# Rounding with one addition, seven tiles turned by DMA transposes, and a new order of all five programs

## What was changed

- A rounded value is made by one addition. For a block with exponent e, the constant M is 1.5 times a power of two so large that bf16 keeps just the wanted bits of `v/16 + M`. M comes from the upper half of the block maximum, on GpSimd for weights and hidden tiles and on VectorE for the normalised rows.
- For weights and normalised rows a second step subtracts M again. For hidden tiles M stays in: the 64 pairs of block constants are appended as a 17th chunk of 128 columns, and `wpT` gets a 17th chunk with the negated sums of each half block of `w_proj`, made by 16 products with a banded matrix. Each `proj` has 17 products in place of 16.
- Hidden tiles 0 to 6 are turned by `dma_start_transpose` on the queue of SyncE, 128 x 2176 bf16 at a time, in place of TensorE transposes and ScalarE copies. Tile 7 keeps the old way.
- The order of all five programs is new; `hqT` has 3 places instead of 4, 18 filler products of TensorE are gone (6 stay beside the 24 at the start), the keys are written in one piece, and their centring and the masking of scores move from GpSimd to VectorE.

```diff
-                nc.vector.tensor_scalar(q_inv[:, i % 2, 0:n].bitcast(I32), top.bitcast(I32), EXP_BITS, EXP_BITS,
-                                        ALU.bitwise_and, ALU.bitwise_xor).then_inc(q_scale, 1)
...
-                nc.vector.tensor_tensor(q_val[:, i % 2, cols].rearrange(shape, j=BLK // 2, w=2),
-                                        q_num[:, i % 2, cols].rearrange(shape, j=BLK // 2, w=2), pair, ALU.mult)\
-                    .then_inc(q_done, 1)
+            def hid_max(n):
+                dve.wait_ge(staged, 2 * n + 2)
+                nc.vector.tensor_reduce(h_top[:, n % 2, :], hid[n % HID_RING].rearrange("p (b j) -> p b j", j=BLK), AX.X, ALU.max,
+                                        apply_absolute_value=True).then_inc(h_max, 1)
+            def hid_out(n):
+                dve.wait_ge(h_scale, n + 1)
+                for h in (0, 1) if n == LAST else (None,):
+                    b = slice(0, BLOCKS) if h is None else slice(h * HB, (h + 1) * HB)
+                    mid = h_val[:, n % H_RING, WIDE:].rearrange("p (b w) -> p b w", w=2)[:, b, 0:1]
+                    nc.vector.scalar_tensor_tensor(
+                        out=h_val[:, n % H_RING, b.start * BLK:b.stop * BLK].rearrange("p (b j) -> p b j", j=BLK),
+                        in0=hid[n % HID_RING].rearrange("p (b j) -> p b j", j=BLK)[:, b, :], scalar=SHRINK,
+                        in1=mid.broadcast_to([P, b.stop - b.start, BLK]), op0=ALU.mult, op1=ALU.add).then_inc(h_done, 1)
...
+            def h_scales(n):
+                need(pool, h_done, n - 1)
+                if n >= H_RING:
+                    if n - H_RING < FLIPPED:
+                        pool.wait_ge(flipped[n - H_RING], 16)
+                pool.wait_ge(h_max, n + 1)
+                upper = h_top[:, n % 2, :].bitcast(I16).rearrange("p (b h) -> p b h", h=2)[:, :, 1]
+                nc.gpsimd.tensor_scalar(h_pow[:, n % 2, :], upper, FLOOR, WHOLE, ALU.add, ALU.add).then_inc(h_power, 1)
...
+            def flip(n):
+                sp.wait_ge(h_done, n + 1)
+                need(sp, proj_done, n - HQT_RING + 1)
+                sp.dma_start_transpose(hqT[:, n % HQT_RING, :, :], h_val[:, n % H_RING, :]).then_inc(flipped[n], 16)
...
+            def block_sums(*quarters):
+                for u in quarters:
+                    pe.wait_ge(turned_out, UNIT["wp", u, 1] + 1)
...
+                    for c in range(u * KC, (u + 1) * KC):
+                        mm = nc.tensor.matmul(proj_banks[1][:, :], bands[:, 120 - 8 * c:248 - 8 * c], wpT[:, c, :],
+                                              start=(c == 0), stop=(c == HC - 1))
...
+                    if T < FLIPPED:
+                        pe.wait_ge(flipped[T], 16)
...
-            warm(KEEP_WARM[0])
```

More of the change, by code:

```diff
@@ L29 @@
 HALF = WIDE // 2
+BLOCKS = WIDE // BLK
+HB = HALF // BLK
 TURNS = HALF // P
 W_RING = 3
-HQT_RING = 4
+Q_RING = 2
+H_RING = 2
+HQT_RING = 3
 HID_RING = 4
@@ L35 @@
 M_BITS = 3
-EXP_BITS = 0x7F800000
 EXP_BITS_HI = 0x7F80
+MIDDLE_HI = 0x0040
+STEP = 1 << 7
+FLOOR = 0.5 - STEP // 2
+WHOLE = float(1 << 30)
+SHRINK = 2.0 ** -4
 LEAST = 2.0 ** -126
 MASKED = -3.0e38
-CONSTS = (-0.5, LN_EPS, -1.0)
-UNSCALE = 2.0 ** (-2 * M_BITS)
+CONSTS = (-0.5, -1.0)
+UNSCALE = 1.0 / (SHRINK * SHRINK)
 ATTN_SCALE = 1.0 / float(np.sqrt(np.float32(E)))
 PART_ROWS = (0, 64, 96)
[L46 to L61, removed]
+QUANT = [
+    ("wfc", 0), ("wfc", 1), ("wfc", 2), ("wfc", 3), ("x", 0), ("wp", 0), ("x", 1), ("wp", 1), ("x", 2),
+    ("wp", 2), ("wp", 3), ("x", 3),
+]
@@ new lines @@
+PLACE = {job: i for i, job in enumerate(QUANT)}
+W_JOBS = [job for job in QUANT if job[0] != "x"]
+PARTED = 1
+TURNS_OF = {"wfc": 2, "wp": 2, "x": 1}
+LAST = ALL_TILES - 1
+UNITS = [
+    ("wfc", 0, 0), ("wfc", 0, 1), ("wfc", 1, 0), ("wfc", 1, 1), ("wfc", 2, 0), ("wfc", 2, 1), ("wfc", 3, 0),
+    ("wfc", 3, 1), ("x", 0, 0), ("wp", 0, 0), ("x", 1, 0), ("wp", 0, 1), ("wp", 1, 0), ("wp", 1, 1),
+    ("x", 2, 0), ("wp", 2, 0), ("wp", 2, 1), ("wp", 3, 0), ("wp", 3, 1), ("x", 3, 0), ("hid", 7, 0),
+    ("hid", 7, 1), ("hid", 7, 2),
+]
@@ L62 @@
+UNIT = {unit: k for k, unit in enumerate(UNITS)}
+FLIPPED = ALL_TILES - 1
+JOBS = [
+    ("k", 0), ("k", 1), ("k", 2), ("xT0", 0), ("k", 3), ("xT0", 1), ("key_bias", 0), ("xT0", 2), ("keys", 0),
+    ("v", 0), ("key_mean", 0), ("xT0", 3), ("v", 1), ("v", 2), ("v", 3), ("xT1", 0), ("xT1", 1), ("xT1", 2),
+    ("xT1", 3),
+]
 JOB = {job: j for j, job in enumerate(JOBS)}
 JOB_BANKS = 4
[L65 to L78, removed]
@@ L189, in xattn_ffn @@
         w_loaded = [sem(f"w_loaded{i}") for i in range(W_RING)]
-        parts_loaded = [[*(sem(f"part_loaded{n}_{r}") for r in range(WIDE // E - 1)), w_loaded[n]] for n in range(W_RING)]
-        x_ahead = sem("x_ahead")
+        part_loaded = [*(sem(f"part_loaded{r}") for r in range(WIDE // E - 1)), w_loaded[0]]
         x_loaded = [sem(f"x_loaded{g}") for g in range(GROUPS)]
@@ L263, in _ @@
[L263 to L271, removed]
@@ L272, in _ @@
-            for T in range(ALL_TILES):
+                    sp.wait_ge(q_added, PLACE[W_JOBS[n - W_RING]] + 1)
+                sp.dma_start(w_in[:, n % W_RING, :].rearrange("p (r k) -> p r k", k=E),
+                             (wfc_g if kind == "wfc" else wp_g)[u]).then_inc(w_loaded[n % W_RING], 16)
+            def load_rows(g):
+                sp.dma_start(xin[g][:, :, :], x_g[g]).then_inc(x_loaded[g], 16)
+                sp.dma_start(mask_in[g][:, :], mask_g[g]).then_inc(mask_loaded[g], 16)
@@ new lines, in last_stores @@
+            def last_stores():
+                for s in stored:
+                    sp.wait_ge(s, 16 * (ALL_TILES // 2))
+            load_part(0)
+            load_part(1)
+            load("wk")
+            load("ctx")
+            load("columns")
+            load_part(2)
+            load_rows(0)
+            load_part(3)
+            load("wq")
+            load("wv")
+            load_weights(1)
+            load_rows(1)
+            load("bias")
+            load("bo")
+            load_weights(2)
@@ L279, in _, with w_scale @@
+            load("wo")
+            load_weights(3)
+            load("bfc")
+            for n in range(4, 7):
+                load_weights(n)
+            flip(0)
+            load_weights(7)
+            flip(1)
+            store(0)
+            flip(2)
+            store(1)
+            flip(3)
+            flip(4)
+            store(2)
+            flip(5)
+            flip(6)
+            for n in range(3, 8):
+                store(n)
+            last_stores()
         @block.gpsimd
         def _(pool):
+            def w_scale(*job):
+                i, w = PLACE[job], W_JOBS.index(job)
+                slot = i % Q_RING
+                pool.wait_ge(w_max, w + 1)
+                upper = q_top[:, slot, :].bitcast(I16).rearrange("p (b h) -> p b h", h=2)[:, :, 1]
+                nc.gpsimd.tensor_scalar(q_pow[:, slot, :], upper, FLOOR, WHOLE, ALU.add, ALU.add).then_inc(q_power, 1)
+                pool.wait_ge(q_power, w + 1)
+                nc.gpsimd.tensor_scalar(q_mid[:, slot, :, :].bitcast(I16), spread(q_pow[:, slot, :], 2), WHOLE + STEP,
+                                        WHOLE - STEP // 2, ALU.max, ALU.subtract).then_inc(q_scale, 1)
@@ L370, in _ @@
+            rstd_2(0)
+            rstd_2(1)
+            rstd_1(1)
+            w_scale("wp", 0)
+            alive(1)
+            w_scale("wp", 1)
+            h_scales(0)
+            rstd_2(2)
+            rest_of_bias(1)
+            h_scales(1)
+            w_scale("wp", 2)
+            w_scale("wp", 3)
+            rstd_2(3)
+            for n in range(2, 8):
+                h_scales(n)
         @block.scalar
@@ L390, in job_away, with turn_away @@
                 o.then_inc(job_out, 1)
-            def turn_away(job):
-                kind, n = job
-                for h in range(HALVES[STEP[job]]):
-                    k = halves_before(STEP[job]) + h
+            def turn_away(kind, n, h):
+                if True:
+                    k = UNIT[kind, n, h]
                     act.wait_ge(turned, k + 1)
@@ new lines, in _ @@
+            job_away("xT0", 0)
+            job_away("k", 3)
+            job_away("xT0", 1)
+            job_away("key_bias", 0)
+            job_away("xT0", 2)
+            job_away("keys", 0)
+            job_away("v", 0)
+            cut_bias(0)
+            job_away("xT0", 3)
+            turn_away("wfc", 0, 0)
+            for n in range(1, 4):
+                job_away("v", n)
+            turn_away("wfc", 0, 1)
+            exps(0)
+            attn_seed(0, 0)
+            turn_away("wfc", 1, 0)
@@ new lines, in _ @@
+            probs_out(0)
+            turn_away("wfc", 1, 1)
+            job_away("xT1", 0)
+            attn_seed(0, 1)
+            attn_out(0, 0)
+            attn_seed(0, 2)
+            job_away("xT1", 1)
+            attn_out(0, 1)
+            attn_seed(0, 3)
+            job_away("xT1", 2)
+            attn_out(0, 2)
```

(336 more changed lines are left out.)

703 lines of the change are left out of this document (271 added, 432 removed).

## The program it belongs to

```python
# x [4, 2048, 512], ctx [4, 77, 512], mask [4, 2048, 77]
x = x + xattn(layernorm(x), ctx, mask, Wq, bq, Wk, bk, Wv, bv, Wo, bo)
x = x + ffn(layernorm(x), w_fc, b_fc, w_proj, b_proj)

def block_quant(v):                   # blocks of 32 along the last axis, 3 mantissa bits
    e = floor(log2(max(abs(v_block), 2.0 ** -126)))
    return round(v_block / 2.0 ** (e - 3)) * 2.0 ** (e - 3)

def ffn(x, w_fc, b_fc, w_proj, b_proj):
    h = einsum('bsk,nk->bsn', block_quant(x), block_quant(w_fc)) + b_fc        # 512 -> 2048
    h = gelu(h, approximate=False)
    return einsum('bsk,nk->bsn', block_quant(h), block_quant(w_proj)) + b_proj # 2048 -> 512
```

## The kernel as it stood

| | |
|---|---|
| three runs | 173.97, 174.5, 174.75 us (median 174.5) |
| profiled execution, slowest core's span | 171.8 us |
| spans of the eight cores | 163.7 to 171.8 us |
| busy: PE / DVE / ACT / POOL | 142.1 / 129.1 / 105.8 / 24.3 us |
| a 256 KB store of `out`, from issue to landing | 2.4 us |
| first `fc` on the chain of waits | 77.85 us |

### One profiled run, no edit

How to read it: one execution, slowest core, us unless ns; L and a number is a source line. 1 busy time by engine, 2 the same in 40 slices (tenths; PEclk the granted TensorE clock), 3 DMA queues, 4 the chain that set the end, 5 groups by cost and what they waited for, 6 DMA issues and landing times.

```text
span 171.8 us, 2237 instructions; the slowest of 8 cores (163.7 to 171.8 us)
## 1 busy us (share of the span) xinstructions
PE 142.1 (83%) x842; PEld 88.4 (51%) x842; DVE 129.1 (75%) x184; ACT 105.8 (62%) x155; POOL 24.3 (14%) x40
## 2 busy tenths in 40 slices
PE   4929999598999797928578499679996979999991
PEld 1409998598966366313223165243553525555550
DVE  4675999907645974999598082999999999999800
ACT  3014253600184774795964889999996699766451
POOL 3005013601501224600000242000000000000000
PEclk9995579955559999996978969999999999999999
DMA  5989999999980050000000000000000003111112
GB/s 160 230 240 359 259 351 345 350 328 333 320 302 1 2 210 34 4 0 0 0 0 0 0 4 0 0 0 0 0 4 0 2 0 122 65 61 61 61 49 77
DMA packets 7640, 18.61 MB, mean 108 GB/s; under 512 B 1022, under 2 KB 1406, under 8 KB 6862
## 3 DMA queue, kind: packets, MB, share of 16 engines
q1 hardware_dynamic: 7630, 18.47, 32.9%
HBM read 16.37 MB, written 2.10 MB: 107 GB/s over the span
## 4 chain that ended last, share of the span: by engine, by line
PE 52%; ACT 34%; DMA 4%; issue 3%; SPq 3%; POOL 2%; DVE 1%; ACTq 0%
PE fc_ps L630 12%; ACT hid L500 8%; ACT fc_ps L486 8%; PE proj_ps L727 7%; PE attn_ps L727 7%; PE fc_ps L707 6%; PE attn_ps L649 6%; PE turn_ps L605 6%; DMA bv_col<-in_bv 4%; ACT wpT L418 3%; ACT hqT L418 3%; ACT xn L478 3%; PE attn_ps L680 3%; PE proj_ps L638 2%; PE proj_ps L680 2%
## 5 line engine op out<-in xcount | busy, mean ns | idle before, releaser
L707 PE MATMUL fc_ps<-wfcT,xqT 128*128 128x512 bf16 x128 | 32.9, 412 | 3.0 <-ACT xqT L418 1.6
L605 PE MATMUL turn_ps<-identb,q_val 128*128 128x128 bf16 x288 | 22.2, 234 | 5.3 <-ACT wpT L418 4.4
L605 PEld LDWEIGHTS turn_ps<-identb,q_val 128*128 128x128 bf16 x288 | 20.2, 107 | 11.1 <-issue 6.6
L707 PEld LDWEIGHTS fc_ps<-wfcT,xqT 128*128 128x128 bf16 x128 | 12.9, 105 | 21.3 <-issue 5.6
L907 DVE TENSOR_TENSOR q_val<-q_num,q_sc 128x2048 bf16<-128x2048 int16 (+1 forms) x22 | 23.0, 1046 | 0.4
L500 ACT ACTIVATE hid<-fc_ps 128x1024 f32<-128x1024 f32 x16 | 16.2, 1017 | 7.8 <-PE fc_ps L707 7.7
L862 DVE TENSOR_REDUCE q_top<-hid 128x64 f32<-128x2112 f32 x8 | 18.8, 2346 | 2.0 <-ACT hid L500 2.0
L418 ACT ACTIVATE hqT<-turn_ps 128x1024 bf16<-128x1024 bf16 x16 | 15.7, 1018 | 6.0 <-PE turn_ps L605 6.0
L890 DVE SCALAR_TENSOR_TENSOR q_num<-hid,q_inv 128x2048 int16<-128x2048 f32 (+1 forms) x10 | 18.6, 1856 | 0.0
L890 DVE SCALAR_TENSOR_TENSOR q_num<-w_in,q_inv 128x2048 int16<-128x2048 f32 x8 | 18.3, 2282 | 0.0
L486 ACT ACTIVATE fc_ps<-bfc 128x1024 f32<-128x1024 f32 x16 | 16.5, 1028 | 0.4
(11 more groups left out here) (100 smaller groups left out, 196.2 us busy)
## 6 DMA issues: line engine op xcount, KB each, us to landing
w_in<-in_w_proj SPq DMA_DIRECT2D x4, 1024.0 KB, 13.9
w_in<-in_w_fc SPq DMA_DIRECT2D x12, 256.0 KB, 8.1
out<-x SPq DMA_DIRECT2D x8, 256.0 KB, 2.4
hid<-in_WkT SPq DMA_DIRECT2D x1, 1024.0 KB, 8.9
x<-in_WqN SPq DMA_DIRECT2D x1, 1024.0 KB, 9.9
xin<-in_x SPq DMA_DIRECT2D x2, 512.0 KB, 11.8
w_in<-in_w_fc SPq DMA_DIRECT2D x1, 1024.0 KB, 15.7
x<-in_WvT SPq DMA_DIRECT2D x1, 1024.0 KB, 16.9
```

Of the source, the lines that this page charges most:

```text
L605: mm = nc.tensor.transpose(turn_ps[k % 2][:, j * P:(j + 1) * P], q_val[:, i % 2, col:col + P], identb[:, :])
L707: mm = nc.tensor.matmul(fc_ps[u][:, j * E:(j + 1) * E], xqT[:, T, c, :], wfcT[:, c, cols], start=False, stop=(c == KC - 1), skip_group_che ...
```

## Timing with the edit

The changed kernel took 163.17 us (median of four runs, 160.56 to 164.66) against 174.39 us for the kernel before (four runs, 173.97 to 174.75). The profiled execution of the changed kernel is the slowest of its four, 164.66 us, and its slowest core spans 162.9 us.

The account below looks back on a forecast made before the run. VectorE was taken to set the pace from 115 us, with TensorE keeping the end from much before 160 us. From 174.5 us, 15 saved on VectorE and 4.5 given back in the tail made 164.0 us, range 157 to 171.

Parts of the forecast that it names:

- From 115 us on VectorE sets the pace.: Late in the kernel before: VectorE busy 14.97 and 14.79 of 15 us, stopping about 2.5 us after 160.
- VectorE's saving of 15 us: Eight hidden tiles lose a last product and two scale instructions, 13 us; scales of `w_proj` give about 2 us more.
- TensorE's floor: First `fc` at 78 us and some 80 us of TensorE work behind it keep the end from much before 160 us.
- The tail of 13.5 us behind VectorE: After VectorE's end: tile 6's transfer, two tiles of products, a copy and the store, 13.5 us against 9 before.
- The way to a slower kernel: Seven DMA transposes of 12 us each in one queue hold VectorE and TensorE back: about 190 us, slower chance 0.08.
- The first 80 us: Start of the kernel, up to about the first `fc`: its new order may give or take a few us.

## Looking back

### Why the prediction was right in its time and wrong in part of its reasons

The forecast was 164.0 us with a range of 157 to 171, and the kernel took 163.2 us against 174.4. The main cause is that two chains of nearly equal length were shortened together. Before the change, the chain of ScalarE's copies with TensorE's transposes and products set the end, and VectorE's rounding ended close behind it. Turning the tiles by DMA transfers shortens the first, and cheaper rounding of the hidden tiles (one addition, nothing multiplied or subtracted after it) shortens the second. Measured on the kernel before, with the execution counted from the first `fc` to the end: 94.1 us; 95.0 us with the transfers alone (176.3 us in all); 94.1 us with the last product of the hidden tiles' rounding left out alone (175.1 us); 89.2 us with both (170.0 us). Undone one at a time in the changed kernel, where that part takes 86.4 us, each costs most of the 7.7 us gained there or more: 95.5 us with TensorE turning the tiles again (170.8 us), 93.4 us with the constant M subtracted from the hidden tiles again and the 17th product of each tile left out (169.3 us).

The two chains were near but not equal. In the kernel before (core 1), VectorE's last instruction, then TensorE's turn of what it wrote, and the turn's length:

```profile
161.93 0.69 DVE L907 TENSOR_TENSOR q_val<-q_num,q_sc 128x1024 bf16<-128x1024 int16 x1
...
164.16 0.45 PE turn_ps L605 x8
```

The piece, half of tile 7, lay ready for 1.5 us before TensorE came to it. With a turn of 0.45 us, a copy of 1.0 us and eight products of 1.73 us behind it, VectorE's chain could have let the last product end at 165.8 us instead of 168.3 us; by the other half of that tile it is 166.2 us. So it was some 2 us shorter, an estimate from these rows. With transfers the chain leaves VectorE at tile 6, which was rounded at 156.3 us: 4.4 us of transfer and 8.2 us of products and turns of tiles 6 and 7 give 168.9 us, 0.6 us later than measured without them. The transfers alone changed the part behind the first `fc` by +0.9 us.

**Where the 11.2 us come from.** 4.9 us are those two together (94.1 to 89.2). 2.8 us more lie behind the first `fc` (89.2 to 86.4): there the changed kernel also has no scale instructions for hidden tiles and `w_proj` on VectorE, and another order; the shares of these two are not known. The remaining 3.5 us lie ahead of the first `fc`, by the difference. The traces agree in size: the latest core of four kernels with the old order began its `fc` at 77.9, 78.8, 78.4 and 79.5 us, mean 78.7 us, and of four with the new order at 76.4, 76.7, 74.0 and 73.5 us, mean 75.2 us. That is eight executions, and in the two that were profiled for the kernels compared here the difference is only 1.5 us. Which part of the change does this is open: ahead of the first `fc` the order, the size of the loads, the rounding of `w_fc` and the number of filler products all differ, and no kernel ran with one of them alone. The size is loose too: by the ratio 0.923 the whole gain would be 13.4 us and this remainder 5.7 us.

**"From 115 us on VectorE sets the pace."** This step was wrong as it stood. VectorE was indeed busy for 14.8 to 15.0 of each 15 us, but with 7.8 us of its busy time taken away its last instruction ended 4.7 us earlier and the part behind the first `fc` did not get shorter (94.1 us both times). The chain of waits of the kernel before, share of the span by engine:

```profile
PE 52%; ACT 34%; DMA 4%; issue 3%; SPq 3%; POOL 2%; DVE 1%; ACTq 0%
```

TensorE ran without a gap from 141.6 us to the last product. Full and on the chain are two things, and so are off the chain and free to grow: with the transposes gone, VectorE became the chain at once.

**VectorE's saving of 15 us.** The sum let all of it arrive at the end (174.5 - 15 + 4.5), though the same text said that TensorE would hold some of it back. It measured 13.5 us of busy time, of which about 12 us show in the moment its last instruction ends, counted from the first `fc` (84.8 to 72.7 us). Less the longer tail, 4.4 us, that is the 7.7 us gained there, where the sum had 10.5. The 3.5 us ahead of the first `fc`, which the sum had put at nothing, made up for the missing 3 us. So that 164.0 us came within 1 us of the measured median is in part luck. The durations read from the rows held: 1.2 us for the last product and about 0.2 us for each scale instruction.

**TensorE's floor.** Right in size and for the end. Some 80 us of work behind a first `fc` at 78 us was to keep the end from coming much before 160 us; measured were 76.8 us of busy time in the 86.6 us of the slowest core, and from 131.7 us to the last product TensorE has no gap. Ahead of that it is not the only limit: between 80 and 131.7 us the chain passes over VectorE, GpSimd, ScalarE and the transfer of tile 2 as well. The products of a tile take the 3.9 us that were worked out (0.22 and 3.67 us).

**The tail of 13.5 us behind VectorE.** Its size was near (the start of VectorE's last instruction to the end is 15.0 us, 13.8 us from its end), but its reason was wrong. It was to be the transfer of tile 6 with 5 us; such transfers measured 4.5 us in the median. That of tile 6 was issued at 145.7 us, so it landed near 150.2 us, while TensorE came to tile 6 at 151.5 us and did not wait. The queue of products sets the tail, with 1.3 us to spare. The transfer does stand on the chain where VectorE sets the end: with the transfers alone on the kernel before, 4.37 us lie between VectorE's last instruction for tile 6 and TensorE's products.

**The way to a slower kernel.** It was a transfer of 12 us for each of the seven tiles. They took 4.5 us in the median and 6.2 us at most on the eight cores, 557 KB each, which is 124 GB/s at 4.5 us, with the time to start in it. The Trainium skill, Advanced Engine Details and Errata, section X-Bar Transpose (TRN2), says that transposing transfers are as fast as plain ones; the trace agrees as far as it goes, since a plain store of 262 KB took 2.5 us, 105 GB/s counted in the same way; no run here moves the same bytes both ways.

**The first 80 us.** They were left at "a few" us either way, and were 3.5 us of the 11.2. The spread between cores goes with TensorE's granted clock. In the kernel before, the three cores that had it at 1.00 from 30 to 60 us began their `fc` at 68.8 to 70.8 us, the five that had less at 74.2 to 77.9 us. Core 3 had it at 1.00 (2.4 GHz) from 30 to 45 us and its 32 score products took 3.81 us; core 1 had a mean of 0.62, part of the stretch at 1.2 GHz, and took 6.59 us. Their TensorE had been busy for 14.63 of the 15 us before in both. Core 3 began its `fc` at 69.7 us, core 1 at 77.9 us; the score products are 2.8 us of these 8.2 us. What gives one core the lower clock is not shown. The metric takes the slowest core, so it takes the core whose clock was low there.

### What to carry to other kernels

When several engines are each 90% full or more, take the work off the chain of waits and then ask which second chain ends just behind it. Here the transfers alone and the last product left out alone were worth nothing and both together 5 us, so a part that "does not help" was still needed. Price a change on a nearly tied kernel by the pair, and test it both ways: alone on the old kernel and undone alone in the new one. Where cores differ, cut the span at an event that comes after their differences (the first `fc` here): the part behind it agreed within 2 us between the cores of each of the two kernels and shows effects that the whole time hides.

### What was not expected of the hardware

Small GpSimd instructions took three to four times as long beside some VectorE instructions. The same `rstd` of 128x2 took 0.72 and 2.69 us in the changed kernel (the timeline of GpSimd and of VectorE, core 3; start, duration, then the instruction):

```profile
61.32 0.72 POOL L376 TENSOR_TENSOR rstd<-var,consts 128x2 f32<-128x2 f32 x1 [5.36 <-DVE var L1164]
...
88.60 2.69 POOL L376 TENSOR_TENSOR rstd<-var,consts 128x2 f32<-128x2 f32 x1 [0.65 <-DVE var L1164]
```

```profile
88.42 2.28 DVE L1085 SCALAR_TENSOR_TENSOR h_val<-hid,h_val 128x2048 bf16<-128x2048 f32 x1
91.32 1.11 DVE L1169 SCALAR_TENSOR_TENSOR shift<-mv,rstd 128x2 f32<-128x2 f32 x1 [0.61 <-POOL rstd L376]
```

The long one began just after a VectorE instruction with two inputs in SBUF and ended 0.6 us after it. Then a VectorE instruction of 128x2 took 1.11 us beside a GpSimd instruction of 1.15 us; the same one took 0.16 us at 62.1 us, with GpSimd idle. The Trainium skill, SBUF — State Buffer, section SBUF: two separate sides, states that a VectorE instruction with two SBUF inputs and a GpSimd instruction that reads SBUF hold one pair of ports by turns, each for its whole length; these lines agree. The scale instructions that the change moved to GpSimd meet this too (the first of the two took 0.44 us at 128.3 us and 1.48 us at 120.8 us).
